# Spreads and convolution taps in pairs on TensorE, with the split's transposes and VectorE's sums moved

### What does this kernel compute?

```python
def _ddf_mul(x, cf, sf):                       # K = 3, PAD = 1
    xp = jnp.pad(x, ((0, 0), (0, 0), (PAD, PAD), (PAD, PAD)))
    out = jnp.zeros_like(x)
    for t in range(K * K):
        u, v = (t // K, t % K)
        patch = xp[:, :, u:u + H, v:v + W]
        out = out + patch * cf[:, :, t, None, None] * sf[:, t:t + 1, :, :]
    return out

sf = jnp.einsum('bchw,kc->bkhw', x, Ws) + bs[None, :, None, None]
sf = _filter_norm_spatial(sf)                  # over the 9 taps, at each pixel
cf = ...                                       # 9 taps for each channel, from the pooled image
out = _ddf_mul(x, cf, sf)
out = jnp.where(out >= 0, out, NEG_SLOPE * out)
out = jax.lax.conv_general_dilated(out, Wc, window_strides=(1, 1), padding='SAME', ...)
return x + out + bc[None, :, None, None]
```

### What does the change do?

In each step TensorE does the spreads of taps (0, 1), (2, 3), (4, 5), (6, 7) and then (8), each group followed by the convolution taps of the same numbers. `filters` and `turn_filters` stand ahead of the second and third group; `turn_split` of the next step stands between the spreads and the convolution taps of (6, 7). VectorE does the `add` of tap 7 right behind tap 7, ahead of tap 8, and some of the small filter operations stand at other taps, `filter_normalise` behind the step's last `add`. On ScalarE `filt_split_mid` stands ahead of `leaky`.

```diff
--- before.py
+++ after.py
@@ -68,6 +68,7 @@
 SF_HI, SF_MID, SF_LO = slice(0, 3), slice(3, 5), slice(5, 6)
 CF_HI, CF_MID, CF_LO = slice(1, 6, 2), slice(2, 5, 2), slice(0, 1)
 CHAIN = (6, 7, 8)
+TAP_PAIRS = ((0, 1), (2, 3), (4, 5), (6, 7), (8,))
 NPOOL = 6
 POOL_STEPS = 6
 FREED_AT = {1: 1, 2: 5, 3: 2, 4: 3, 5: 4}
@@ -569,17 +570,19 @@
             turn_split(0)
             pe.wait_ge(sel_cf_done, 1)
             for i in range(NS):
-                for t in range(TAPS):
-                    spread_filter(i, t)
+                for pair in TAP_PAIRS:
+                    if i % 2 == 0 and i // 2 + 1 < NF:
+                        if pair[0] == 2:
+                            filters(i // 2 + 1)
+                        if pair[0] == 4:
+                            turn_filters(i // 2 + 1)
+                    for t in pair:
+                        spread_filter(i, t)
+                    if pair[0] == 6 and i + 1 < NS:
+                        turn_split(i + 1)
                     if i >= LAG:
-                        conv_tap(i - LAG, t)
-                    if i % 2 == 0 and i // 2 + 1 < NF:
-                        if t == 0:
-                            filters(i // 2 + 1)
-                        if t == 2:
-                            turn_filters(i // 2 + 1)
-                    if t == TAPS - 1 and i + 1 < NS:
-                        turn_split(i + 1)
+                        for t in pair:
+                            conv_tap(i - LAG, t)
             for b in range(NS - LAG, NB):
                 for t in range(TAPS):
                     conv_tap(b, t)
@@ -760,12 +763,11 @@
                     filt_keep(f)
                 if more and not even:
                     filt_split(f)
+                    filt_split_mid(f)
                 if i:
                     leaky(i - 1)
                 if more and even:
                     filt_square(f)
-                if more and not even:
-                    filt_split_mid(f)
                 if i < len(NORM["act"]):
                     normalise(i)
                 if more and even:
@@ -1162,22 +1164,23 @@
                     wait_normalised(dve, row)
                 for t in range(TAPS):
                     tap(i, t)
+                    if t == CHAIN[1]:
+                        add(i, t)
                     if more and even:
-                        if t == 4:
+                        if t == 5:
                             square_sum(f)
-                        if t == 6:
+                        if t == 7:
                             filter_reciprocal(f)
-                        if t == 7:
-                            filter_normalise(f)
                     if more and not even:
-                        if t == 2:
+                        if t == 1:
                             split_residue(f)
                         if t == 4:
                             split_last(f)
-                add(i, CHAIN[1])
                 if i >= LAG:
                     final(i - LAG)
                 add(i, CHAIN[2])
+                if more and even:
+                    filter_normalise(f)
             for b in range(NS - LAG, NB):
                 final(b)
```

### Where does the old version spend its time?

One profiled execution on the slowest core, in us unless ns is written; L12 is line 12 of the kernel. 1 busy time (PEld: TensorE's weight loads), 2 busy tenths in 40 slices (PEclk: granted clock), 3 DMA queues, 4 the chain that ended last, 5 costly groups with the idle time before them and its releaser, 6 DMA issues.

```text
span 1009.5 us, 18474 instructions; the slowest of 8 cores (1001.9 to 1009.5 us)
## 1 busy us (share of the span) xinstructions
PE 900.3 (89%) x7234; PEld 462.5 (46%) x7234; DVE 852.4 (84%) x1115; ACT 431.8 (43%) x873; POOL 745.7 (74%) x416
## 2 busy tenths in 40 slices
PE   4999999999999999366989898989899899989896
PEld 4888888888888878211222222222222222222222
DVE  3699889999999988678898889888988898898872
ACT  1656777776777777333223222323232322221210
POOL 3357777777777777369788878887978787788770
PEclk9899999999999999666999999999999999999999
DMA  8422232233223111300113131313232223222212
GB/s 207 143 86 86 86 97 86 86 89 94 86 86 96 46 45 44 77 17 1 42 42 84 43 84 43 84 43 77 50 78 49 69 57 71 55 64 63 63 42 63
DMA packets 36896, 71.31 MB, mean 71 GB/s; under 512 B 4701, under 2 KB 21598, under 8 KB 34890
## 3 DMA queue, kind: packets, MB, share of 16 engines
q1 hardware_dynamic: 36522, 69.87, 26.5%
q10 hardware_dynamic: 288, 0.27, 0.1%
HBM read 36.31 MB, written 16.78 MB: 53 GB/s over the span
## 4 chain that ended last, share of the span: by engine, by line
PE 56%; DVE 26%; ACT 8%; issue 7%; DMA 1%; SPq 0%; POOL 0%; DVEq 0%; ACTq 0%
PE bank L530 25%; PE bank L514 13%; PE bank L449 9%; DVE bank L1010 6%; DVE work L1026 4%; PE bank L392 4%; DVE work L1019 4%; ACT work L602 3%; DVE work L821 3%; ACT work L628 2%; PE bank L478 2%; DVE work L802 2%; PE bank L413 2%; DVE work L1010 2%; DMA image<-in_x 1%
## 5 line engine op out<-in xcount | busy, mean ns | idle before, releaser
L530 PE MATMUL bank<-image,l1c 64*64 64x512 f32 x2304 | 313.4, 619 | 12.5 <-DVE work L1026 12.5
L1010 DVE TENSOR_TENSOR work<-bank,image 128x1024 f32<-128x1024 f32 (+1 forms) x231 | 276.3, 1205 | 56.8 <-PE bank L514 56.7
L449 PE MATMUL bank<-work 128*64 128x128 f32 (+1 forms) x2304 | 270.1, 268 | 0.7 <-DVE work L867 0.7
L449 PEld LDWEIGHTS bank<-work 128*64 128x64 f32 x2304 | 231.2, 138 | 18.1 <-issue 1.3
L514 PE MATMUL bank<-work,sel_sf 108*128 108x512 bf16 x585 | 185.9, 400 | 48.4 <-ACT work L693 32.5
L628 ACT ACTIVATE work<-work 128x1024 f32<-128x1024 f32 x128 | 134.2, 1048 | 52.5 <-DVE work L858 50.5
L514 PEld LDWEIGHTS bank<-work,sel_sf 108*128 108x128 bf16 x585 | 35.3, 98 | 258.2 <-issue 166.5
L1210 POOL TENSOR_TENSOR work<-l0c,work 128x1024 f32<-128x1024 f32 x45 | 106.2, 2361 | 30.8 <-PE bank L449 28.9
L530 PEld LDWEIGHTS bank<-image,l1c 64*64 64x64 f32 x2304 | 61.9, 132 | 139.9 <-issue 111.4
L693 ACT ACTIVATE work<-bank 108x1024 bf16<-108x1024 bf16 (+1 forms) x33 | 33.4, 1011 | 208.7 <-PE bank L497 208.7
L1263 POOL TENSOR_TENSOR work<-work 128x1024 f32<-128x1024 f32 (+1 forms) x33 | 77.0, 2332 | 56.6 <-DVE work L1019 56.2
(11 more groups left out here) (121 smaller groups left out, 1102.6 us busy)
## 6 DMA issues: line engine op xcount, KB each, us to landing
work<-image SPq DMA_DIRECT2D x128, 128.0 KB, 2.4
out<-work SPq DMA_DIRECT2D x64, 256.0 KB, 3.2
image<-in_x SPq DMA_DIRECT2D x14, 1024.0 KB, 6.3
work<-in_xt SPq DMA_DIRECT2D x51, 256.0 KB, 3.5
work<-in_xt SPq DMA_DIRECT2D x17, 288.0 KB, 3.8
image<-in_x SPq DMA_DIRECT2D x4, 256.0 KB, 6.8
work<-in_x SPq DMA_DIRECT2D x1, 1024.0 KB, 5.2
l1c<-in_l_const SPq DMA_DIRECT2D x1, 571.5 KB
```

The costliest lines, as they stand in the source:

```text
L449: mm = pe.matmul(low_ps[m % 2][C * s:C * s + C, out_lo:out_hi], xt_sb[:, NG * q + j, s, :], moving[:, lo:hi], start=(j == 0), stop=(j == N ...
L530: mm = pe.matmul(conv_ps[C * h:C * h + C, s, :], wconv_sb[C * s:C * s + C, t, :], E[C * s:C * s + C, r0:r0 + 2, dx:dx + W], start=(t == 0) ...
L1010: dve.tensor_tensor(dst.rearrange("p (r w) -> p r w", w=W), spread.rearrange("p (r w) -> p r w", w=W), E[:, r0:r0 + rows_of(i), dx:dx + W] ...
```

### What were the times without the change?

| what | value |
|---|---|
| time, median (lowest to highest) | 1010.59 us (1009.6 to 1013.62) |
| the profiled execution's own time | 1011.31 us |
| its span, slowest core (all cores) | 1009.5 us (1001.9 to 1009.5) |
| TensorE busy | 900.3 us, 89% |
| VectorE busy | 852.4 us, 84% |
| GpSimd busy | 745.7 us, 74% |
| ScalarE busy | 431.8 us, 43% |
| TensorE's waits for ScalarE's L693, 500 to 990 us | 30.1 us, 27 times |
| TensorE's waits for VectorE's L1026, 500 to 990 us | 10.8 us, 29 times |

### Faster or slower?

New time over old: 1.0298, so slower.

The changed kernel takes 1042.35 us (median of four runs, 1037.32 to 1062.18) against 1010.1 us for the kernel before: a ratio of 1.0298, with a 95% interval of 1.0248 to 1.0348. The ratio leaves out the slowest of the four executions, in which the cores of one die ran at a lower clock than those of the other. The kernel is slower by 3%, where 0.8% faster was forecast. The profiled execution took 1037.32 us.

What follows compares the result with a forecast made beforehand. TensorE was taken to set the pace between step boundaries and VectorE at them. 7 us from 29 full steps and about 1 us from the rest, off 1010.6, gave 1003 us, range 996 to 1010 us.

Steps and rivals of the forecast that it cites:

- Pairs cost less than alternating: TensorE inside a step: two spreads and two convolution taps take 2.9 us paired instead of 3.12 us in turn.
- My strongest way to a slower kernel: Paired instructions keep 0.54 and 1.02 us; the longer boundary costs about 0.5 us per step, 1025 us; chance of slower 0.09.
- Spread 1 waits for the last add, and TensorE idles 2 us there: Step boundary: spread 1 needs tap 8's add, which stands behind the residual (2.32 us for the two); TensorE idles 2 us.
- VectorE's row from tap 6 to the last add: Step boundary, counted from spread 6: VectorE's operations take 7.6 us in all, 8.0 with the reciprocal of even steps.
- its terms from spread 6 to spread 1: Boundary: 0.58 us to the start, three operations of 1.15 us, then tap 8, residual and add; given as 7.6 us.
- The failed step: Step boundary: both convolution taps follow spread 1, spread 6 to spread 2 takes 10.0 to 10.4 us, TensorE idling 2 us.
- the step at 0.25 us gained: Each of 29 full steps with a convolution gains 0.1 to 0.4 us, on the mean 0.25: 7 us.
- 8 us off: Whole kernel: 7 us from 29 steps and about 1 us from the other steps, off 1010.6 us.

### Why was the prediction wrong?

**The main cause of the slowdown is TensorE's granted clock.** The change leaves TensorE with nothing to do for 2.2 to 2.6 us at each step boundary (before: 1.1 us, a spread, 0.3 us). At 22 of the 29 boundaries from 490 us on (before: 2 of 29) the clock falls to 0.50, which is 1.2 GHz, in that pause or within 1.4 us behind it; the first pair of convolution taps then takes 2.9 to 3.7 us instead of 1.95. Eight matmuls that nobody needs, put into the pause at each boundary, took the kernel from 1042.35 to 1001.69 us (ratio to the kernel before 0.9902): TensorE waited for the same add of VectorE, and resumed its useful work as late as without them, but the clock no longer fell. So the fallen clock costs about 41 us, more than the measured slowdown of 32 us (1010.1 to 1042.35 us), as it also eats what the change gains. The slow pairs of convolution taps are 29.4 us of it. The rest is not shown item by item; other instructions beside them are slow as well, for example spread 1 with 1.03 us instead of 0.60 where the clock had fallen in the pause.

**Pairs cost less than alternating: right.** I forecast 2.9 us for two spreads and two convolution taps done in pairs, instead of 3.12 us in turn; the trace after has 2.84 us. The two spreads in a row, which I put at 0.99 us though no row of the kernel before had shown them, take 0.96 us. My strongest way to a slower kernel, that paired instructions would keep the prices they have in turn, did not happen: the risk I named was the wrong one.

**Spread 1 waits for the last add, and TensorE idles 2 us there: right.** I had VectorE's row from tap 6 to the last add, a boundary of 10.0 or 10.4 us from spread 6 to spread 2 of the next step, and 2 us of idle time; measured were 2.18 and 2.56 us idle, and, in the kernel with the pause filled, 10.2 (without the filter matmuls) and 10.4 us from spread to spread. A part of the sum was a little short: its terms from spread 6 to spread 1 add up to 7.5 us, it said 7.6 and 8.0 us, and the traces have 7.8 and 8.0 us.

**The failed step: that idle time was priced at nothing beyond itself.** The sum took both convolution taps behind spread 1 at 1.9 us and the step at 0.25 us gained, though the one pause of 2 us was longer than the 1.1 and 0.3 us that the rows of the kernel before could speak for. The runs showed 2.9 to 3.7 us for these two taps at 22 of 29 boundaries. With the clock kept the sum holds: 8 us off was forecast, and the filled kernel is 8.9 us under the kernel before (1010.56 us beside it); per step 0.25 us was forecast, and two steps take 33.49 us in it instead of 33.93, which is 0.22 us a step.

**Which part of the change does it.** Neither half is harmless. With the pairing undone and the rest kept the kernel took 1058.72 us: the early transposes and tap 7's early add let spread 0 go at once, and a single wait of 1.64 or 1.88 us is left behind it, and the clock falls at all 29 boundaries. With the pairs alone it took 1060.05 us: convolution tap 0 no longer stands in the wait ahead of spread 1, so the waits are 1.11 and 1.45 us, and again the clock falls at all 29. Filling the pause of the former brought it from 1058.72 to 1017.34 us; for the latter no run separates the clock from the rest. The first half has also a small cost of its own: filled, and with the clock at 1.00 at all boundaries, 28 of its steps take 484.17 us against 476.52 us before. Both halves together (1042.35 us) lose less than either alone.

**The cure shows the same.** With taps 0 and 1 alone put back to spread, convolution tap, spread, convolution tap, and all else of the change kept, the kernel took 984.75 us, ratio 0.9732 (0.9699 to 0.9765): a convolution tap stands in the wait, the clock stays at 1.00 from 515 us to 955 us, and the other pairs' gain remains. Putting the last add ahead of the residual instead gave 1011.8 us (1.0013 of the kernel before), with the clock falling at 11 of 29 boundaries only.

### What carries over to other kernels?

When a change moves work out of a place where an engine waits, ask what that work did there: an instruction that filled a wait was free, and on TensorE it may have been holding the clock as well. Price a longer pause on TensorE twice, once as time and once as the next few microseconds at half speed, and look at the granted clock by stretches of 1 us behind the pause rather than at the busy share. Do not go by the length of a pause alone: here shorter pauses lost the clock more often than longer ones of the same kernel. To tell a lost clock from a lost order, put work that nobody needs into the pause; here it gave 41 us back.

### What did the runs show of the hardware?

TensorE's granted clock fell behind pauses of a length and form that differ little from others behind which it stayed. What stood at a boundary, and at how many of the 29 boundaries from 490 us on the clock fell (slowest core; mean is its clock over the span):

| kernel | idle before the instructions at the boundary, us | clock falls at | mean |
|---|---|---|---|
| before | 1.12, spread, 0.32 | 2 | 0.963 |
| changed | 2.18 or 2.56 | 22 | 0.929 |
| changed, pause filled | 0.45 or 0.83 | 0 | 0.968 |
| taps 0 and 1 unpaired | 1.04; or 1.42, two taps with spreads, 0.47 | 0 | 0.972 |
| pairing undone | 1.64 or 1.88 | 29 | 0.927 |
| last add first | 1.12 or 1.50, spread, 0.58 | 11 | 0.949 |
| pairs alone | 1.11, spread, 1.45 | 29 | 0.926 |
| pairing undone, filled | 0.34 or 0.58 | 0 | 0.973 |

The length of the pause does not settle it. In the changed kernel the clock fell at all 14 boundaries with a pause of 2.18 us and at 7 of the 14 with one of 2.56 us; with the last add first, at 10 of the 14 with a wait of 1.12 us and at none of the 14 with 1.50 us. What decides between them these runs do not show. Equal pauses did not always end alike: behind 2.56 us the pair took 1.95 us at 549.61 us and 3.11 us at 584.66 us in the run of the changed kernel; from its timeline of TensorE (L531 is the convolution tap, two of them in each row):

```profile
549.61 1.95 PE L531 MATMUL bank<-image,l1c 64*64 64x512 f32 x16
...
584.66 3.11 PE L531 MATMUL bank<-image,l1c 64*64 64x512 f32 x16
```

Within the second layer the clock in stretches of 1 us was 1.00 or 0.50, or a mix of both in the stretch where it changed. The Trainium skill, TensorE: Matmul & The Clock Gate, section "What's actually happening", has the clock in two states, 1.2 and 2.4 GHz, set by how busy TensorE has been; this case agrees, with 0.50 and 1.00 in the traces, and with a clock that stayed at 1.00 once extra matmuls filled the pause. The Trainium skill, TensorE: Matmul & The Clock Gate, section "A second HAM failure mode: psum-queue depth-cycling", tells of a kernel in which TensorE's short pauses between groups of matmuls, as it cycles through PSUM buffers, come often enough to make the clock swing; the changed kernel agrees, with waits of 2.18 and 2.56 us for a PSUM buffer that VectorE had not yet read, and a clock that fell at 22 of 29.

A second finding is that of alternation on TensorE at full clock: a spread (all 128 columns) and a convolution tap (four quarters of the array) cost 0.54 + 1.02 us in turn, and 2.84 us for two and two. The Trainium skill, TensorEngine Tiling (Array Packing), section "Key Properties", says that changing the tiling mode drains TensorE. By that page of the Trainium skill each pair saves two such changes; the 0.28 us saved per pair agree with it, though no run here shows the drain itself.
